# Attention of an adaLN block on eight cores: totals and projection matmuls between the two score pairs of a double step

**Trace summary.** How to read it: one execution, slowest core, us unless ns; L and a number is a source line. 1 busy time by engine, 2 the same in 40 slices (tenths; PEclk the granted TensorE clock), 3 DMA queues, 4 the chain that set the end, 5 groups by cost and what they waited for, 6 DMA issues and landing times.

```text
span 2286.8 us, 31369 instructions; the slowest of 8 cores (2266.7 to 2286.8 us)
## 1 busy us (share of the span) xinstructions
PE 1773.6 (78%) x10247; PEld 626.3 (27%) x10416; DVE 1601.6 (70%) x1745; ACT 1378.9 (60%) x1472; POOL 59.7 (3%) x79
## 2 busy tenths in 40 slices
PE   0577868888888888888888874786677787777777
PEld 0233312222222222222222221232233333332333
DVE  3566558676676767666767766848588888888892
ACT  4444469999999999999999994965421111111200
POOL 1000000000000000000000010000000000000000
PEclk9799989999999999999999997998799998988989
DMA  9743264232322223113122272111223233233224
GB/s 274 135 115 75 52 179 158 71 84 61 87 57 59 84 61 91 53 60 84 61 80 66 61 183 91 38 42 37 68 98 111 92 129 110 102 119 111 92 92 138
DMA packets 124267, 215.10 MB, mean 94 GB/s; under 512 B 68304, under 2 KB 68432, under 8 KB 120528
## 3 DMA queue, kind: packets, MB, share of 16 engines
q1 hardware_dynamic: 93696, 149.12, 21.2%
q0 software_dynamic: 30128, 59.77, 10.7%
q10 hardware_dynamic: 288, 4.19, 0.6%
HBM read 186.98 MB, written 34.47 MB: 97 GB/s over the span
## 4 chain that ended last, share of the span: by engine, by line
PE 33%; ACT 18%; DVE 18%; issue 12%; DVEq 11%; DMA 7%; SPq 1%; ACTq 1%; POOL 0%; POOLq 0%
ACT pb L585 15%; PE pv_ps L1177 7%; PE s_ps L1159 7%; PE aux L1107 4%; PE sm_ps L1185 4%; DVEq L1016 3%; DVEq L980 3%; DVE qt L1018 2%; PE gu_ps L1266 2%; DVE hq L1034 2%; PE dn_ps L1288 2%; DMA xs<-x 2%; DVEq L724 2%; DVEq L1001 2%; DMA wv<-wqkv 1%
## 5 line engine op out<-in xcount | busy, mean ns | idle before, releaser
L585 ACT ACTIVATE pb<-s_ps,negc 128x1024 bf16<-128x1024 f32 x1024 | 1063.0, 1113 | 129.1 <-PE s_ps L1161 126.7
L1159 PE MATMUL s_ps<-qb,kb 64*128 64x512 bf16 x1024 | 379.5, 383 | 150.7 <-ACT pb L585 133.7
L1161 PE MATMUL s_ps<-qb,kb 64*128 64x512 bf16 x1024 | 387.1, 391 | 0.0
L1177 PE MATMUL pv_ps<-pb,vb 128*64 128x512 bf16 x2048 | 321.9, 394 | 28.5 <-DVE so L850 27.8
L624 ACT ACTIVATE qa<-qt 128x2048 bf16<-128x2048 f32 (+1 forms) x32 | 57.7, 1803 | 309.0 <-DVE qt L1003 309.0
L1266 PE MATMUL pj_ps<-h2q,wgu 128*128 128x512 bf16 x689 | 178.8, 415 | 75.3 <-DVE hq L1034 73.8
L1107 PE MATMUL aux<-h,wqk 128*128 128x512 bf16 x660 | 202.6, 392 | 20.8 <-DVE nall L749 10.5
L1266 PE MATMUL gu_ps<-h2q,wgu 128*128 128x512 bf16 x690 | 174.4, 407 | 45.0 <-DVE hq L1034 43.9
L1288 PE MATMUL dn_ps<-hq,wd 128*128 128x512 bf16 x691 | 172.2, 410 | 44.3 <-DMA wd<-wq_dr 43.3
L1185 PE MATMUL sm_ps<-pb,ones 128*32 128x512 bf16 x2048 | 205.9, 392 | 0.0
L1159 PEld LDWEIGHTS s_ps<-qb,kb 64*128 64x128 bf16 x1024 | 92.2, 93 | 404.1 <-issue 397.8
(11 more groups left out here) (131 smaller groups left out, 2100.1 us busy)
## 6 DMA issues: line engine op xcount, KB each, us to landing
wgu<-wq_dr SPq DMA_DIRECT2D x44, 1024.0 KB, 4.9
wd<-wq_dr SPq DMA_DIRECT2D x41, 512.0 KB, 4.8
xs<-x SPq DMA_DIRECT2D x8, 2048.0 KB, 13.9
wtile<-wmod POOLq DMA_DIRECT2D x16, 1024.0 KB, 5.1
wq_dr<-wout SPq DMA_DIRECT2D x32, 512.0 KB, 3.7
wtile<-wgate POOLq DMA_DIRECT2D x11, 1024.0 KB, 8.1
wtile<-wup POOLq DMA_DIRECT2D x11, 1024.0 KB, 8.3
wtile<-wdown POOLq DMA_DIRECT2D x10, 1024.0 KB, 8.6
```

Of the source, the lines that this page charges most:

```text
L585: e.activation(pbuf[G % NPB][:], s_ps[G % 2][:], AF.Exp, bias=negc[pp % 2][:], scale=0.125).then_inc(s_E, 1)
L1159: e.matmul(s_ps[G % 2][:, 0:512], kb[u][0:64, P * kt:P * (kt + 1)], qb[u][0:64, QS * qs:QS * (qs + 1)], start=True, stop=True, tile_positi ...
L1161: e.matmul(s_ps[G % 2][:, 512:1024], kb[u][64:128, P * kt:P * (kt + 1)], qb[u][64:128, QS * qs:QS * (qs + 1)], start=True, stop=True, tile ...
L1177: e.matmul(pv_ps[64 * hi:64 * hi + 64, :], vb[pp % 2][:, kt + u, 64 * hi:64 * hi + 64], pbuf[(G + u) % NPB][:, QS * hi:QS * (hi + 1)], sta ...
```

**Old kernel.**

| | us |
|---|---|
| time, median of 3 runs | 2278.46 (2278.37 to 2284.7) |
| profiled execution, its own time | 2288.37 |
| its span, slowest core (others 2266.7 to 2282.2) | 2286.8 |
| TensorE matmul busy | 1773.6 (78%) |
| VectorE busy | 1601.6 (70%) |
| ScalarE busy | 1378.9 (60%) |

**Task.**

```python
mod = (_silu(L0_c) @ L0_wmod).reshape(L0_c.shape[0], 6, 1, -1)
sa, ca, ga, sb, cb, gb = (mod[:, i] for i in range(6))   # ga, gb kept at least 0.25 in magnitude
h = _layernorm(x, axis=-1) * (1 + ca) + sa
x = x + ga * _L0_attn_ref(h, w_qkv, w_proj, b_proj)
h = _layernorm(x, axis=-1) * (1 + cb) + sb
x = x + gb * _L0_ffn_ref(h, w_gate, w_up, w_down)

# _L0_attn_ref, per head
attn = softmax(q * HD ** -0.5 @ k.T)
out = attn @ v                      # then w_proj and b_proj
# _L0_ffn_ref: every input and weight of a linear layer quantized to FP4 in blocks of 16
h = _silu(fp4_linear(x, w_gate)) * fp4_linear(x, w_up)
return fp4_linear(h, w_down)
```

**Change tried.** The weighted sums and the totals, which were one function with one semaphore, become two, `weigh` (s_PV) and `total` (s_SM). The order in a double step was: score, score, weighted sums and totals of the double step before, projection. It becomes: score, totals of two double steps before, the first matmul of each projection due, score, weighted sums of the double step before, the rest of the projection. The skipped lot of a block's second double step is gone. An exponential now waits for the totals that last read its buffer, and VectorE for the sums and the totals in turn. The tables that spread the projection are changed so that every double step of a middle block has one or two matmuls.

```diff
-    MID_MM = ((0, 4, 0, 2, 2, 0, 0, 0, 0, 0, 0, 0, 0, 0, 0, 0),
-              (0, 0, 0, 0, 0, 2, 1, 2, 1, 2, 0, 0, 0, 0, 0, 0),
-              (0, 0, 0, 0, 0, 0, 0, 0, 0, 0, 2, 1, 1, 2, 1, 1))
+    MID_MM = ((2, 1, 2, 1, 2, 0, 0, 0, 0, 0, 0, 0, 0, 0, 0, 0),
+              (0, 0, 0, 0, 0, 1, 2, 1, 2, 2, 0, 0, 0, 0, 0, 0),
+              (0, 0, 0, 0, 0, 0, 0, 0, 0, 0, 1, 1, 2, 1, 1, 2))
...
-    LAST_MM = ((0, 8, 0, 0, 0, 0, 0, 0, 0, 0, 0, 0, 0, 0, 0, 0),
+    LAST_MM = ((2, 2, 2, 2, 0, 0, 0, 0, 0, 0, 0, 0, 0, 0, 0, 0),
...
@@ ScalarE
                 if G >= NPB:
-                    e.wait_ge(s_PV, G - NPB + 1)
+                    e.wait_ge(s_SM, G - NPB + 1)
@@ VectorE
             e.tensor_copy(so[k % 2][:], pv_ps[:]).then_inc(s_oev, 1)
+            e.wait_ge(s_SM, KT * (k + 1))
             e.tensor_copy(ss[:], sm_ps[:]).then_inc(s_sev, 1)
@@ TensorE
+            i.then_inc(s_PV, 2)
+
+        def total(G):
+            b, kt = divmod(G, KT)
             if kt == 0 and b >= 1:
                 e.wait_ge(s_sev, b)
...
-            i.then_inc(s_PV, 2)
+            i.then_inc(s_SM, 2)
...
+            def part(j, n0, n1):
+                for u in range(3):
+                    lo, n = sum(MM[u][:j]), MM[u][j]
+                    if tiles and n > n0:
+                        project(t + u, lo + n0, lo + min(n, n1))
             for j in range(KT // 2):
                 G = KT * b + 2 * j
                 score(G)
+                if G >= 4:
+                    total(G - 4)
+                part(j, 0, 1)
                 score(G + 1)
-                if j == 2:
-                    weigh(G - 4)
-                if j != 1 and G >= 2:
+                if G >= 2:
                     weigh(G - 2)
+                part(j, 1, KC)
                 if tiles:
-                    for u in range(3):
-                        lo, n = sum(MM[u][:j]), MM[u][j]
-                        if n:
-                            project(t + u, lo, lo + n)
...
+        total(KT * NB - 4)
         weigh(KT * NB - 2)
+        total(KT * NB - 2)
```

More of the change, by code:

```diff
@@ L218, in build @@
     d_v = sems("d_v", 2)
-    s_S, s_E, s_PV, s_oev, s_sev = (sem(n) for n in ("s_S", "s_E", "s_PV", "s_oev", "s_sev"))
+    s_S, s_E, s_PV, s_SM, s_oev, s_sev = (sem(n) for n in ("s_S", "s_E", "s_PV", "s_SM", "s_oev", "s_sev"))
     d_s1, d_s2, d_s3, d_s4 = sems("d_s1_", 2), sems("d_s2_", 2), sems("d_s3_", 2), sems("d_s4_", 2)
@@ L1176, in weigh @@
                 for hi in range(2):
-                    e.matmul(pv_ps[64 * hi:64 * hi + 64, :], vb[pp % 2][:, kt + u, 64 * hi:64 * hi + 64],
-                             pbuf[(G + u) % NPB][:, QS * hi:QS * (hi + 1)], start=(kt + u == 0),
-                             stop=(kt + u == KT - 1), tile_position=(0, 64 * hi))
+                    i = e.matmul(pv_ps[64 * hi:64 * hi + 64, :], vb[pp % 2][:, kt + u, 64 * hi:64 * hi + 64],
+                                 pbuf[(G + u) % NPB][:, QS * hi:QS * (hi + 1)], start=(kt + u == 0),
+                                 stop=(kt + u == KT - 1), tile_position=(0, 64 * hi))
+            i.then_inc(s_PV, 2)
+        def total(G):
+            b, kt = divmod(G, KT)
             if kt == 0 and b >= 1:
```

**Estimate beforehand.** ScalarE's exponentials were taken as the limit, with TensorE nearly level. Waits of 81.7 us less 22 us kept gave a gain of about 60 us, so 2220 us was expected, between 2200 and 2256.

**Outcome.** Change in run time: -3.4%.

| | before | after |
|---|---|---|
| time, median, us | 2278.41 | 2202.92 (2202.15 to 2204.7) |
| ratio, 95% interval | | 0.9663 (0.9646 to 0.9681) |
| profiled execution, its own time / span, us | 2288.37 / 2286.8 | 2202.15 / 2200.6 |
| attention in the trace, median of eight cores, us | 1187.7 | 1106.0 |

The gain is 75.5 us. The spans differ by more, 86.2 us, since the profiled execution of the kernel before took 10 us longer than its median. In these two traces attention is 81.7 us shorter (counted from the starts of the exponentials, summed over the blocks), and the rest, by the median spans of the eight cores (2278.4 and 2193.0 us), by some 4 us. Some executions of the kernels in this text were disturbed, with a lower granted clock on one die or both, and every ratio and time given here leaves these out.

A forecast was written before the change was run, and what follows sets the result against it.

The forecast's parts named there:

- ScalarE's exponentials limit attention and wait for score pairs: Over 28 of 32 attention blocks, 705 exponentials fill 734.4 of 800 us; 62.2 of 63.6 us between are score waits.
- dividing the work in halves near one exponential: TensorE's double step splits into 0.98 us and 0.87 or 1.19 us, each near one exponential; most waits should close.
- The bound that the prediction gave for the old order: TensorE's 1.53 us with one projection matmul must fit, with handshakes, inside two exponentials of about 1.02 us; with two, not.
- the prize of 81.7 us: ScalarE's waits for score matmuls over all attention, 111.6 us, without the single stall of 29.9 us.
- the 22 us of waits that were to stay: ScalarE's waits kept in attention after the change: 0.8 us per block, in 28 blocks.
- the four blocks without projections: Attention blocks outside the 28 counted; expected to stay as they were.
- a double step of two projection matmuls: On TensorE, 2.17 us with the projection split in two groups, against 1.85 us with one matmul; mean 2.01 us.
- the two engines are about level: In attention after the change, double steps of 2.01 us mean and norm matmuls leave TensorE about level with ScalarE.
- VectorE has slack for shorter blocks: VectorE waits 159.2 us for blocks' last totals in 28 blocks, 5.7 us each; blocks shorter by 2 us leave slack.
- the long stall near the end of attention: A single ScalarE wait of 29.9 us near the end of attention, expected to stay.
- The rival that changeovers between tilings would make the kernel slower: TensorE's double step 0.09 us longer over 448 double steps, +40 us, 2318 us; chance of slower 0.08.

**Why the prediction was right, and where it was off.**

**Main cause.** The order of TensorE's work around the score pairs made ScalarE wait, and the new order removed that. With everything of the change but the order (evened tables, no postponed sums) the kernel took 1.0007 times the time before; with the order and the old tables it took 0.9718 times, 64 of the 75.5 us. Of the two things that moved between the score pairs, the totals alone gave 0.9730 and the projection matmul alone 0.9837; both are needed for the full 0.9663.

**Step by step.** The prediction was 2220 us, 2200 to 2256; measured were 2202.92.

- That ScalarE's exponentials limit attention and wait for score pairs was right. In the kernel before, TensorE did 1.53 us of work (with one projection matmul) or 1.75 us (with two) between the freeing of a score buffer and the next score pair, and 213 times ScalarE waited. After the change such a stretch is 1.20 us at most, but where small matmuls for the norms follow (1.28 us, and 1.40 at the end of a head pair) and in the few double steps of a head pair's last block that have three projection matmuls (1.41 to 1.49 us); 18 waits of over 0.15 us are left.
- That dividing the work in halves near one exponential closes most waits was right. The bound that the prediction gave for the old order was too wide: it said that the stretch has to fit inside two exponentials with the handshakes, and that it does not with two projection matmuls. With one, 1.53 us, ScalarE was held as well, with 1.29 to 1.33 us between the starts of two exponentials. The stretches measured here that began with a wait for the buffer, with ScalarE not held just before, put the limit at 1.20 us, and what is over it shows about one for one (1.41 us gives 1.22 instead of 1.005, 1.75 gives 1.55). The half of 1.20 us, forecast as 1.19, just fits. That 1.41 us would still fit was expected of a variant with the whole projection behind the weighted sums, and was wrong: a middle block takes 33.72 us there instead of 32.75.
- Mis-sized were both terms of the sum, the prize of 81.7 us and the 22 us of waits that were to stay. The prize is idle time as the profile counts it. A wait also ends an overlap of two records of 1.11 us that would have started 1.005 us apart, so ScalarE's busy time fell by 12.1 us as well. Of that idle time 9.7 us stayed. By the starts of the exponentials the prize was 115 us and 37 us stayed, so both terms were too small and part of the error cancelled: 78 us on the profiled cores, where 60 were forecast. (Of the 81.7 us, 5.3 lay in the four blocks without projections, which the prediction itself expected to stay as they were.) By the medians of eight cores attention lost 81.7 us, equal to the prize by chance; the timed gain is 75.5, and 2202.92 us is only 3 us inside the range.
- That a double step of two projection matmuls takes TensorE 2.17 us, with the projection in two groups, was right to the hundredth (803.08 to 805.25 us in the trace). What follows from it was only half seen: in the last block of each head pair, where the first eleven of 16 double steps have two or more, TensorE is now the limit. In such a stretch after the change TensorE (the first busy figure) is busy all of the time:

```profile
803.00:824.00 21.00, 21.00 (x144) 6.37 (x143) 14.91 (x19) 20.39 (x20) 0.88 (x1) 1.00 0.13 41
```

The exponentials start 1.01 and 1.16 us apart by turns, 2.17 us a pair, and the records of 1.11 us hide that wait almost wholly. These blocks gained 1.6 us each, the middle ones (the other three of a head pair, without the very first block) 3.3:

| block, median of eight cores, us | before | after | totals between | projection between | new order, old tables | old order, new tables |
|---|---|---|---|---|---|---|
| middle blocks | 36.06 | 32.75 | 33.72 | 34.61 | 33.22 | 36.24 |
| last block of a head pair | 37.28 | 35.70 | 34.97 | 35.93 | 36.13 | 36.81 |

- A block of the last head pair without projections takes 32.16 us after the change, so a middle block, with 32.75 us, is within 0.6 us of what ScalarE allows. TensorE's work there, 16 double steps of 2.01 us in the mean, is 32.2 us and the norm matmuls, so that the two engines are about level, as forecast. In the last block of a head pair one group of projection behind the weighted sums (34.97 us) is better than two divided groups (35.70): there the divided projection costs TensorE more than it saves in waits. Dividing two matmuls takes 0.32 + 0.32 us against 0.54 in one group, 0.10 us more. The Trainium skill, TensorEngine Tiling (Array Packing), section "Key Properties", states that changing the tiling mode drains TensorE; these 0.10 us may hold such a drain and more, which no run here took apart.
- That VectorE has slack for shorter blocks was right: it still waits 115.1 us for TensorE in attention, 159.2 before. That the long stall near the end of attention stays was right: 30.8 us against 29.9. In the chain of work it stands behind the issue of the load of x and a store of quantized weights, which took 25.2 us before the change and 25.8 us after it; VectorE, which waits for that store, is late to copy the sums out of PSUM.
- The rival that changeovers between tilings would make the kernel slower, at 2318 us, did not come: TensorE had the room, 89% busy before and 98% after in mid-attention.

**What to carry to other kernels.**

Where a producer refills two buffers of a consumer, look not only at the sum of its work but at the longest stretch that it does between the buffer's release and the next refill. Here a stretch of 1.20 us still fitted a consumer's step of 1.005 us, and a longer one held the consumer although TensorE had idle time elsewhere. Put the side work in about equal parts behind each refill, and look first for the piece that shortens the longest stretch most: here the totals, 0.34 us, which alone brought four fifths of the gain. When you size such waits, take the distance between starts of the consumer's instructions and not the idle time between their records.

**What the runs showed of the hardware.**

Records of ScalarE's exponentials of 128 x 1024 are 1.11 us, but they start 1.005 us apart when nothing holds them; so a delay of up to about 0.1 us between starts doesn't show as idle time at all. TensorE ran at 98% busy over 750 us of mixed tilings (64-row, 32- and 64-column and full) with the granted clock at 1.00, as at 89% before. Two projection matmuls of 512 columns took 0.54 us by starts in one group, and 0.32 us each where other tilings stood between them.
